# Routing and the experts in one block, with the slot table made in two parts

## The chip, the cores and the metric

The kernel runs on one core of a Trainium2 chip. The metric is the device time of one execution in microseconds (us). Before the change the median of three runs is 1528.02 us (1527.62 to 1536.1); the execution that the profiler recorded took 1526.51 us.

## What is computed

The input is 32 graphs of 256 nodes with 128 features, and one adjacency matrix for each. Two layers follow each other, each of them a graph network and then a feed-forward network. The change touches only the last of the four parts, a mixture of eight experts:

```python
shared = gelu(x @ W1s + b1s) @ W2s + b2s
rw = softmax(x @ Wr);  topw, topi = top_k(rw, 2);  topw = topw / sum(topw)
h = gelu(einsum('bsd,edf->bsef', x, W1p) + b1p)        # 8 experts, 128 -> 512
priv = einsum('bsef,efd->bsed', h, W2p) + b2p          # 512 -> 128
routed = sum over the two chosen experts of topw * priv
```

Each of the 8192 tokens needs only its two best experts.

## The kernel before

The program is a row of blocks. At the end of a block all engines wait for each other, and then each jumps to its code of the next block. The last three are `route`, `experts` and `combine`.

**`route`** (line 1214) sweeps over the 32 graphs, with a body for each engine that handles several graphs at different stages in one step. VectorE (DVE) norms a graph, picks the two best experts of each token and works out to which row of the DRAM table `rows_in` each token goes: each expert owns a region, and a running count `carry` of the tokens given to each expert so far places the next ones. TensorE (PE) makes the router's logits, the counts (`d_pc`) and the shared expert (`d_ph`, `d_py`); ScalarE (ACT) does its gelu. GpSimd (POOL) scatters the normed rows to `rows_in`, four indirect transfers for each graph (L1370). In the last steps DVE also adds a bias to all experts' biases at once (L1415).

After the sweep DVE makes the **slot table** (L1530 to L1550) in a chain of small steps, each of which waits for the one before: 72 slots of 256 rows cover all experts' rows, and for each slot the table holds the expert (`slot_e`) and the first row in `rows_in` (`slot_row`). Each expert's last slot is partly empty, so SP and ACT write padding rows behind each expert's last row (`pad`, L1305 to L1311). POOL waits at the end for all its scatters.

**`experts`** (line 1626) sweeps over the 72 slots. SP reads `slot_row` into a register and gathers the slot's 256 rows (`e_xg`, L1681). PE transposes them (`e_px`), multiplies with the first weights (`e_ph`, L1772; "hidden" below) and, two steps later, with the second (`e_py`, L1764; "product"). DVE copies the expert's first weights to a fixed place (L1700), moves the transposed rows to SBUF (L1702), keeps the rows' target numbers (L1710) and adds the bias to the product (L1696). ACT does the gelu (L1742), and POOL scatters the result to `rows_out` (L1724). PE, ACT and DVE read the slot's expert from `slot_e` into a register (L1671). Two buffers of each kind alternate: SP may gather a slot only when the slot two before it has been transposed and its target numbers kept (L1679, L1680).

**`combine`** reads `rows_out` back, weighs and adds.

In one PE step of `experts` stand the transposes of slot s, the product of slot s-3 and the hidden product of slot s-1.

Of the kernel before, what the change touches and what calls it, by code (L numbers as in the profile page):

```python
# [13 lines left out]
P = 128  # L14
# [37 lines left out]
def sweep(eng, depth, body, units=GRAPHS, tail=None):  # L52


    first = (depth + 3) // 2 * 2

    def peeled(i):
        return lambda lag: graph(i - lag) if 0 <= i - lag < units else None

    for i in range(first):  # L60
        body(peeled(i))
    with eng.Fori(first // 2, units // 2) as j:
# [12 lines left out]
def sweep4(eng, depth, body, units=GRAPHS, start=0):  # L75


    first = (depth + 7) // 4 * 4
    peeled = peeled4

    for i in range(start, first):
        body(peeled(i))
    with eng.Fori(first // 4, units // 4) as j:
        for q in range(4):
            body(lambda lag: (2 * j + (q - lag) // 2, (q - lag) % 2, (q - lag) % 4, j + (q - lag) // 4))
    for i in range(units, units + depth):
        body(peeled(i))

# [1122 lines left out]
ROW = D + 1  # L1211


def route(nc, outer, X, ident, mhalf, lneps, weights, slot_e, slot_row, rows_in, route_weights, weights_in, expert_weights, expert_weights_in, d):


    with ExitStack() as ctx:
# [50 lines left out]
        taken_slots = sb("d_taken_slots", [1, EXPERTS])  # L1268
        end = sb("d_end", [1, EXPERTS])
        skip = sb("d_skip", [1, EXPERTS])  # L1270
# [9 lines left out]
        p_c = bank("d_pc")  # L1280

        consts, table, padded, spare_rows = (sem(n) for n in ("d_consts", "d_table", "d_padded", "d_spare_rows"))
# [21 lines left out]
        def pad(eng, experts):  # L1304

            eng.wait_ge(table, 3)
            for e in experts:
                r = eng.value_load(last[0:1, e:e + 1], min_val=0, max_val=ROWS - SLOT)
                eng.dma_start(rows_in[bass.ds(r, SLOT), :].rearrange("(t p) d -> p t d", p=P),
                              padding[:, e * TILES:(e + 1) * TILES, :]).then_inc(padded, 16)  # L1310
            eng.wait_ge(padded, 16 * EXPERTS)  # L1311

        with nc.Block() as block:
            @block.sync
            def _(sp):
# [7 lines left out]
                sp.wait_ge(consts, 11)  # L1323
                sp.wait_ge(table, 1)
# [4 lines left out]
                pad(sp, range(0, EXPERTS, 2))  # L1329

            @block.gpsimd
            def _(pool):
# [19 lines left out]
                def late_constants():  # L1352
# [4 lines left out]
                    assert n == 11  # L1357
# [19 lines left out]
                for q in range(4):  # L1377
                    pool.wait_ge(scattered[q], 16 * 4 * (GRAPHS // 4))

            @block.vector  # L1380
            def _(dve):
# [29 lines left out]
                def body(at):  # L1411
# [6 lines left out]
                    if g3 and isinstance(pair(g3), int) and number(g3) == 4:  # L1418
                        dve.wait_ge(consts, 11)
                        dve.tensor_copy(padding[:, :, D:ROW].bitcast(I32), dump[:, :].unsqueeze(2)).then_inc(table, 1)  # L1420
# [96 lines left out]
                sweep4(dve, 8, body)  # L1517

                n = 1

                def step(ins):
                    nonlocal n
                    ins.then_inc(table, 1)
                    n += 1
                    dve.wait_ge(table, n)

                taken = carry[0]
                dve.wait_ge(placed, count(graph(GRAPHS - 1), 8))

                step(dve.tensor_tensor(lastf[:, :], taken[0:1, :], start8[0:1, 0, :], ALU.add))  # L1530
                step(dve.tensor_copy(last[:, :], lastf[:, :]))

                step(dve.tensor_tensor(over[:, :, :], taken[0:1, :].unsqueeze(2).to_broadcast([1, EXPERTS, MOST]), multiples[:, :, :], ALU.is_gt))
                step(dve.tensor_reduce(taken_slots[:, :], over[:, :, :], AX.X, ALU.add))
                step(dve.tensor_copy(end[:, :], taken_slots[:, :]))
                for e in range(1, EXPERTS):
                    step(dve.tensor_tensor(end[:, e:e + 1], end[:, e - 1:e], taken_slots[:, e:e + 1], ALU.add))

                step(dve.tensor_scalar(skip[:, :], taken_slots[:, :], -float(SLOT), float(REGION), ALU.mult, ALU.add))
                step(dve.tensor_scalar(rowsf[:, :], slot[:, :], float(SLOT), None, ALU.mult))  # L1540

                wide = [1, SLOTS, EXPERTS]
                step(dve.tensor_tensor(past[:, :, :], slot[:, :].unsqueeze(2).to_broadcast(wide), end[:, :].unsqueeze(1).to_broadcast(wide), ALU.is_ge))

                step(dve.tensor_reduce(slotf[:, :], past[:, :, 0:EXPERTS - 1], AX.X, ALU.add))
                step(dve.tensor_tensor(past[:, :, :], past[:, :, :], skip[:, :].unsqueeze(1).to_broadcast(wide), ALU.mult))
                step(dve.tensor_reduce(skipped[:, :], past[:, :, :], AX.X, ALU.add))
                step(dve.tensor_tensor(rowsf[:, :], rowsf[:, :], skipped[:, :], ALU.add))
                step(dve.tensor_copy(slot_row[:, :, :].rearrange("a j b -> a (j b)"), rowsf[:, :]))
                step(dve.tensor_copy(slot_e[:, :, :].rearrange("a j b -> a (j b)"), slotf[:, :]))  # L1550

            @block.scalar
            def _(act):
# [21 lines left out]
                pad(act, range(1, EXPERTS, 2))  # L1575

            @block.tensor
            def _(pe):
# [38 lines left out]
                sweep4(pe, 7, body)  # L1617

# [5 lines left out]


def experts(nc, outer, ident, slot_e, slot_row, rows_in, rows_out, expert_weights, weights_in):

    with ExitStack() as ctx:
        def sb(name, shape, dt=F32):
            return ctx.enter_context(nc.sbuf_tensor(name, shape, dt))  # L1630

        def two(name, shape, dt=F32):
            return [sb(name + "0", shape, dt), sb(name + "1", shape, dt)]

        def bank(name):
            return ctx.enter_context(nc.psum_tensor(name, [P, 512], F32))

        def sem(name):
            return outer.enter_context(nc.semaphore(name))

        W1, b1, W2, b2 = expert_weights
        xg = two("e_xg", [P, TILES, ROW])
        xT = two("e_xT", [P, NODES])
        W1_here = two("e_W1_here", [P, FF])
        hT = two("e_hT", [P, 4, NODES])
        y = two("e_y", [P, TILES, D])

        to0 = two("e_to0", [P, TILES], I32)
        to1 = two("e_to1", [P, TILES], I32)
        to2 = two("e_to2", [P, TILES], I32)  # L1650
        waited = two("e_waited", [P, 1])
        p_x = bank("e_px")
        p_h = [[bank(f"e_ph{q}{k}") for k in range(2)] for q in range(2)]
        p_y = [bank("e_py0"), bank("e_py1")]

        rows_here = [sem("e_rows_here0"), sem("e_rows_here1")]
        scattered = [sem("e_scattered0"), sem("e_scattered1")]
        relay = sem("e_relay")
        x_turned = sem("e_x_turned")
        x_sb = sem("e_x_sb")  # L1660
        W1_ready = sem("e_W1_ready")
        hidden = sem("e_hidden")
        gelu = sem("e_gelu")
        product = sem("e_product")
        result = sem("e_result")
        kept = sem("e_kept")
        moved = sem("e_moved")
        aimed = sem("e_aimed")

        def expert(eng, s):  # L1670
            return eng.value_load(one(slot_e[0:1, bass.ds(pair(s), 1), par(s):par(s) + 1]), min_val=0, max_val=EXPERTS - 1)  # L1671

        with nc.Block() as block:
            @block.sync
            def _(sp):
                def body(at):
                    if s := at(0):
                        sp.wait_ge(kept, count(s, 1, back=2))
                        sp.wait_ge(x_turned, count(s, 1, back=2))  # L1679
                        r = sp.value_load(one(slot_row[0:1, bass.ds(pair(s), 1), par(s):par(s) + 1]), min_val=0, max_val=ROWS - SLOT)  # L1680
                        sp.dma_start(xg[par(s)][:, :, :], rows_in[bass.ds(r, SLOT), :].rearrange("(t p) d -> p t d", p=P)).then_inc(rows_here[par(s)], 16)  # L1681

                sweep(sp, 0, body, SLOTS)

            @block.vector
            def _(dve):
                dve.wait_ge(weights_in, 64)

                def body(at):
                    if s := at(5):  # L1690
                        dve.wait_ge(scattered[par(s)], 16 * TILES * pair(s))
                        dve.wait_ge(moved, count(s, 1))
                        dve.tensor_copy(to2[par(s)][:, :], to1[par(s)][:, :]).then_inc(aimed, 1)
                        e = expert(dve, s)
                        dve.wait_ge(product, count(s, 1))
# [238 lines left out]
```

## Time and profile before

| | us |
|---|---|
| median of three runs | 1528.02 |
| the profiled execution | 1526.51 |
| span of the trace, first to last instruction | 1524.7 |
| graph network and feed-forward parts, up to about | 995 |
| `route`, about | 995 to 1189 |
| `experts`, about | 1193 to 1474 |
| `combine`, about | 1478 to 1525 |

A row of a timeline gives the start, the time that the instructions took, engine, line, what is written and read, how many there were, and in brackets how long the engine was idle before and which instruction released it. A row of the windows gives busy time and number of instructions of each engine, the granted TensorE clock as a share of full speed, and the share and rate of the DMA engines. PEld is the load of weights into TensorE, and SPq the issue of transfers on SP.

### The profile page before, as it was taken

The page shows a single profiled execution, that of the slowest core. Times are in us where ns is not written, and L with a number is a line of the kernel's source. Part 1 is how long each engine was busy: PE and PEld are TensorE (multiplying, and loading weights), DVE is VectorE, ACT ScalarE, POOL GpSimd, SP SyncE. Part 2 cuts the span into 40 slices and gives each one's busy share as a digit, 9 for nine tenths or more (in the row PEclk, how much of TensorE's full clock was granted, in tenths as well). Part 3 has the DMA queues.
Part 4 walks back from the last instruction along what each step waited for, and adds up shares of the span by engine and source line. Part 5 has one row for each costly group of instructions (what it writes and reads, how often), then busy time and mean ns, then how long its engine had stood idle before and what let it go on. Part 6 is the DMA issues. An engine that isn't in the chain of part 4 may idle for free. (4 is left out here: it accounts for less than half of the span.)

```text
span 1524.7 us, 40165 instructions
## 1 busy us (share of the span) xinstructions
PE 1358.6 (89%) x9480; PEld 1166.4 (76%) x9481; DVE 1112.3 (73%) x4475; ACT 1007.9 (66%) x2901; POOL 562.5 (37%) x871
## 2 busy tenths in 40 slices
PE   5999979999689999999999999969998699999950
PEld 2777769999558877777787888868887599999940
DVE  5999965666699998989898999667787344444426
ACT  3666646666489999999999999835554244444434
POOL 5787721113221111211111110037778355555530
PEclk9999999999889999999999999979999799999985
DMA  6333210000111111110111110043112322222227
GB/s 232 114 90 96 76 46 2 0 0 1 35 33 25 26 28 29 35 28 25 26 25 26 25 28 16 1 151 80 50 50 62 68 71 69 71 72 69 71 89 275
DMA packets 75952, 88.28 MB, mean 58 GB/s; under 512 B 10294, under 2 KB 56246, under 8 KB 75702
## 3 DMA queue, kind: packets, MB, share of 16 engines
q1 hardware_dynamic: 63782, 63.21, 14.9%
q0 software_dynamic: 8704, 17.91, 3.8%
q10 hardware_dynamic: 3344, 5.90, 1.1%
q14 instruction: 91, 0.75, 0.2%
q8 instruction: 31, 0.51, 0.1%
HBM read 56.50 MB, written 24.20 MB: 53 GB/s over the span
## 5 line engine op out<-in xcount | busy, mean ns | idle before, releaser
L1143 PE MATMUL c_po<-c_V,big 128*128 128x128 f32 x2048 | 275.6, 278 | 4.7 <-DVE c_z L940 2.1
L1045 ACT ACTIVATE big<-big,c_shift 128x256 f32<-128x256 f32 x512 | 259.0, 516 | 0.0
L1143 PEld LDWEIGHTS c_po<-c_V,big 128*128 128x128 f32 x2048 | 248.6, 192 | 13.2 <-DVE c_z L940 7.1
L1742 ACT ACTIVATE e_hT<-e_ph,e_b 128x256 f32<-128x256 f32 x288 | 120.5, 470 | 170.9 <-PE e_ph L1772 169.2
L909 DVE CUSTOM_DVE_ANT_0 big<-c_pk,c_mask 128x256 f32<-128x256 f32 x512 | 206.6, 415 | 5.5 <-PEq L481 5.2
L940 DVE SCALAR_TENSOR_TENSOR c_z<-c_po,c_inv,c_z 128x128 f32<-128x128 f32 x448 | 155.6, 347 | 46.2 <-ACT big L1045 17.9
L916 DVE SCALAR_TENSOR_TENSOR big<-big 128x512 f32<-128x512 f32 x256 | 171.2, 678 | 2.3 <-PE c_pk L1101 1.3
L1031 ACT COPY big<-c_pe 128x512 f32<-128x512 f32 x256 | 148.8, 582 | 33.7 <-PE c_pe L108 32.5
L1004 POOL TENSOR_TENSOR c_ve<-c_mv,lneps 128x2 f32<-128x2 f32 x32 | 15.9, 498 | 405.0 <-DVE c_mv L966 405.0
L1724 POOL DMA_INDIRECT rows_out<-e_y,e_to x144 | 140.0, 972 | 57.4 <-issue 57.4
L108 PE MATMUL c_pe<-ident,big 128*128 128x128 f32 x1024 | 153.6, 273 | 0.0
L1764 PE MATMUL e_py<-e_W,e_hT 128*128 x1152 | 140.5, 275 | 0.2 <-issue 0.2
L1772 PE MATMUL e_ph<-e_xT,e_W_here 128*128 128x256 f32 x576 | 138.3, 384 | 0.0
L1370 POOL DMA_INDIRECT rows_in<-d_pay,d_row x128 | 124.4, 972 | 35.5 <-issue 28.8
L1764 PEld LDWEIGHTS e_py<-e_W,e_hT 128*128 128x128 f32 x1152 | 134.5, 192 | 0.5 <-issue 0.4
L1111 PE MATMUL c_pv<-c_values_w,c_fT 128*128 128x512 f32 x256 | 132.9, 601 | 0.0
L1101 PE MATMUL c_pk<-c_head_keys,c_queriesT 128*128 128x256 bf16 x512 | 101.1, 281 | 28.9 <-DVE c_top L909 21.0
L108 PEld LDWEIGHTS c_pe<-ident,big 128*128 128x128 f32 x1024 | 118.4, 141 | 7.1 <-issue 1.9
L1101 PEld LDWEIGHTS c_pk<-c_head_keys,c_queriesT 128*128 128x128 bf16 x512 | 43.3, 99 | 102.6 <-DVE c_top L909 66.0
L1772 PEld LDWEIGHTS e_ph<-e_xT,e_W_here 128*128 128x128 f32 x576 | 105.6, 194 | 11.4
L1045 ACT ACTIVATION_READ_ACCUMULATOR big<-big,c_shift 128x1 f32 x512 | 103.7, 203 | 0.0
L1700 DVE COPY e_W_here<-e_W 128x512 f32 x72 | 30.8, 427 | 94.8 <-PE e_ph L1772 84.9
(228 smaller groups left out, 2852.1 us busy)
## 6 DMA issues: line engine op xcount, KB each, us to landing
e_xg<-rows_in SPq DMA_DIRECT2D x72, 129.0 KB
a_AT<-in_adjT SPq DMA_DIRECT2D x32, 256.0 KB, 2.7
big<-in_WrT SPq DMA_DIRECT2D x32, 256.0 KB, 2.6
c_AN<-in_adj SPq DMA_DIRECT2D x32, 256.0 KB, 2.7
f_y<-rows_out SPq DMA_DIRECT2D x16, 512.0 KB, 4.9
X<-in_x SPq DMA_DIRECT2D x8, 512.0 KB, 4.0
out<-X ACTq DMA_DIRECT2D x8, 512.0 KB, 3.8
c_queriesT<-c_qkT SPq DMA_DIRECT2D x32, 96.0 KB
```

Source lines behind the costliest of these rows:

```text
L108: return nc.tensor.transpose(out, in_, ident)
L909: dve.tensor_tensor_reduce(self.L[par(g)][:, t, h, :], self.p_k[h % 2][:, t * NODES:(t + 1) * NODES], self.mask[par(g)][:, t, :], 1.0, -3. ...
L916: dve.scalar_tensor_tensor(out=e, in0=e, scalar=LEAK, in1=e, op0=ALU.mult, op1=ALU.max).then_inc(self.leaky, 1)
L940: dve.scalar_tensor_tensor(out=self.z[par(g)][:, t * D:(t + 1) * D], in0=self.p_o[i % 2][:, c:c + D], scalar=self.inv[par(g)][:, n:n + 1], ...
L1031: act.copy(self.ET[w % 2][:, :], self.p_e[w % 2][:, :]).then_inc(self.e_sb, 1)
L1045: act.activation(self.E[par(g)][:, t, h, :], self.L[par(g)][:, t, h, :], ACT.Exp, bias=self.shift[par(g)][:, n:n + 1], accum_out=self.tota ...
L1101: mm = self.nc.tensor.matmul(self.p_k[h % 2][:, t * NODES:(t + 1) * NODES], self.queriesT[par(g)][:, h, t * P:(t + 1) * P], self.head_keys ...
L1111: self.nc.tensor.matmul(self.p_v[:, :], self.fT[phase(g)][:, (u // 2) * P:(u // 2 + 1) * P], self.values_w[:, (u % 2) * 512:(u % 2 + 1) * ...
L1143: mm = self.nc.tensor.matmul(self.p_o[i % 2][:, c:c + D], self.ET[w % 2][:, (2 * k + m) * P:(2 * k + m + 1) * P], self.V[par(g)][:, m, n % ...
L1724: pool.indirect_dma_start(out=rows_out, out_offset=bass.IndirectOffsetOnAxis(ap=to2[par(s)][:, t:t + 1], axis=0), in_=y[par(s)][:, t, :], ...
L1764: mm = nc.tensor.matmul(p_y[par(s)][:, t * D:(t + 1) * D], hT[par(s)][:, f, t * P:(t + 1) * P], one(W2[:, bass.ds(e, 1), f * D:(f + 1) * D ...
L1772: mm = nc.tensor.matmul(p_h[par(s)][f // 2][:, (f % 2) * NODES:(f % 2 + 1) * NODES], W1_here[par(s)][:, f * P:(f + 1) * P], xT[par(s)][:, ...
```

## The change

`route` and `experts` become one block. The function `experts` turns into a class `Experts` whose five methods (`sync`, `vector`, `gpsimd`, `scalar`, `tensor`) each hold the old body of one engine; `route` calls them behind its own sweeps. The expert part takes over `route`'s PSUM banks, with one bank added (`d_pfree`).

The slot table is made in two parts. The **early table** has 40 slots and is worked out from the counts after 25 graphs: only slots that are full by then are taken, so they need no padding. Its 15 steps stand in five pieces behind DVE's steps 33 to 37 of `route`'s sweep. The **late table** has the other 32 slots; its 24 steps stand in eight pieces behind DVE's first eight expert steps. SP waits for the scatters of the first 25 graphs and for the early table, gathers slots 0 to 39, writes the eight paddings between the gathers of slots 8 to 15, and before slot 40 waits for all scatters, the paddings and the late table. Running sums over the experts become a product with a triangle and a reduction, in place of a chain of seven additions. ACT writes no padding any more, and reads the slot's expert behind its wait for the hidden product, no longer ahead of it. PE waits before its first expert step until `route`'s last additions are done.

The diff's core (the moved bodies are left out where nothing in them changes):

```diff
+EARLY_GRAPHS = 25
+EARLY = 40
+EARLY_STEPS = 15
+TABLE_STEPS = 24
+class Experts:
...
+    def sync(self, sp):
+        def body(s):
+            sp.wait_ge(self.kept, count(s, 1, back=2))
+            sp.wait_ge(self.x_turned, count(s, 1, back=2))
...
+        sweep(dve, 5, body, SLOTS, head=head)
...
+            if s := at(3):
+                act.wait_ge(self.product, count(s, 1, back=2))
+                act.wait_ge(self.hidden, count(s, 2, 1))
+                e = self.expert(act, s)
...
+        p_free = bank("d_pfree")
...
+        after = Experts(nc, outer, ctx, ident, slot_e, slot_row, rows_in, rows_out, expert_weights, expert_weights_in,
+                        p_x, [p_h, [p_free, p_r]], p_y)
...
-                pad(sp, range(0, EXPERTS, 2))
+
+                for q in range(4):
+                    sp.wait_ge(scattered[q], 16 * 4 * ((EARLY_GRAPHS - q + 3) // 4))
+                sp.wait_ge(early_table, EARLY_STEPS)
+                gather = after.sync(sp)
+                for i in range(2 * EXPERTS):
+                    gather(graph(i))
+                    if i >= EXPERTS:
+                        if i == EXPERTS:
+                            sp.wait_ge(table, 2)
+                        pad(sp, i - EXPERTS)
+                with sp.Fori(EXPERTS, EARLY // 2) as j:
...
+                for q in range(4):
+                    sp.wait_ge(scattered[q], 16 * 4 * (GRAPHS // 4))
+                sp.wait_ge(padded, 16 * EXPERTS)
+                sp.wait_ge(table, TABLE_STEPS)
...
                 sweep4(pool, 7, body)
-                for q in range(4):
-                    pool.wait_ge(scattered[q], 16 * 4 * (GRAPHS // 4))
+                after.gpsimd(pool)
...
+                def early():
+                    step(early_table, dve.tensor_scalar(counts[:, :], carry[EARLY_GRAPHS % 2][0:1, :], -float(SLOT), None, ALU.add))
+                    step(early_table, dve.tensor_tensor(over[:, :, :], counts[:, :].unsqueeze(2).to_broadcast([1, EXPERTS, MOST]), multiples[:, :, :], ALU.is_ge))
+                    step(early_table, dve.tensor_reduce(taken_slots[:, :], over[:, :, :], AX.X, ALU.add))
+                    yield
...
+                    yield from places(early_table, 0, EARLY, None)
...
+                    yield from places(table, EARLY, SLOTS - EARLY, bound[:, 0:1])
+                early_steps, late_steps = early(), late()
+                sweep4(dve, 8, body, tail=lambda k: next(early_steps, None))
...
+                after.vector(dve, lambda i: next(late_steps, None))
...
                 sweep4(act, 6, body)
-                pad(act, range(1, EXPERTS, 2))
+                after.scalar(act)
...
                 sweep4(pe, 7, body)
+                pe.wait_ge(x_sb, GRAPHS)
+                pe.wait_ge(gelu, 4 * GRAPHS)
+                pe.wait_ge(added, GRAPHS)
+                pe.wait_ge(picked, 8 * GRAPHS)
+                after.tensor(pe)
```

How instructions move, at three places. **DVE, where the routing sweep ends.** Before, the whole table, the block's end and then the first slot (`e_W_here` is the copy of the first weights, `e_xT` that of the transposed rows):

```order
L1545 TENSOR_REDUCE d_slotf<-d_past 1x72
L1546 TENSOR_TENSOR d_past<-d_past,d_skip 1x576
L1547 TENSOR_REDUCE d_skipped<-d_past 1x72
L1548 TENSOR_TENSOR d_rowsf<-d_rowsf,d_skipped 1x72
L1549 CAST slot_row<-d_rowsf 1x72
L1550 CAST slot_e<-d_slotf 1x72
L1313 UNCONDITIONAL_BRANCH
L1685 UNCONDITIONAL_BRANCH
L1671 TENSOR_LOAD slot_e
```

In the changed kernel, from the last addition of the routing on:

```order
L1614 TENSOR_TENSOR X<-X,d_py 128x256
L1748 TENSOR_TENSOR d_lastf<-d_carry,d_start 1x8
L1749 CAST d_last<-d_lastf 1x8
L1750 MEMSET d_bound 1x1
L1265 TENSOR_LOAD slot_e
L1265 ISA x2
L1290 ISA
L1290 COPY e_W_here<-e_W 128x512
L1292 COPY e_xT<-d_px 128x256
L1300 COPY e_to<-e_xg 128x2
L1752 MEMSET d_done 1x1
L1753 TENSOR_SCALAR d_bound<-d_end 1x8
```

Three small steps instead of the whole table stand ahead of the first slot, and the two branches at the block's end are gone.

**DVE, at graph 25 in the routing's tail** (`e_b` is the bias of all experts, `d_counts` the first step of the early table). Before:

```order
L1505 TENSOR_TENSOR d_both<-d_hot 128x16
L1510 COPY d_pay<-d_target 128x2 x2
L1415 TENSOR_TENSOR e_b<-e_b,d_b 128x2048
L1423 TENSOR_TENSOR d_carry<-d_carry,d_pc 128x8
L1424 TENSOR_TENSOR d_rank<-d_pc,d_start 128x16
```

Now:

```order
L1686 TENSOR_TENSOR d_both<-d_hot 128x16
L1691 COPY d_pay<-d_target 128x2 x2
L1734 TENSOR_SCALAR d_counts<-d_carry 1x8
L1735 TENSOR_TENSOR d_over<-d_counts,d_multiples 1x256
L1736 TENSOR_REDUCE d_taken_slots<-d_over 1x8
L1596 TENSOR_TENSOR e_b<-e_b,d_b 128x2048
L1604 TENSOR_TENSOR d_carry<-d_carry,d_pc 128x8
```

Three steps of the early table stand ahead of the large bias addition.

**ACT, at the first slots, with the waits.** Before:

```order
L1671 TENSOR_LOAD slot_e [waits e_weights_in]
L1671 ISA x2
L1742 ISA [waits e_hidden,e_product]
L1742 ACTIVATE e_hT<-e_ph,e_b 128x256
L1742 ISA
```

Now:

```order
L1265 TENSOR_LOAD slot_e [waits e_hidden,e_product,e_weights_in]
L1265 ISA x2
L1331 ISA
L1331 ACTIVATE e_hT<-d_ph,e_b 128x256
L1331 ISA
```

The load of the expert's number now comes behind the wait for the hidden product, between it and the gelu.

## Rows read from the trace of the kernel before

**Rows 1.** Windows, steady slots: length, busy PE PEld DVE ACT POOL, clock, DMA share, GB/s

```profile
1200.00:1300.00 100.00, 100.00 (x687) 92.90 (x686) 42.89 (x160) 45.18 (x108) 53.39 (x75) 0.99 0.25 69
```

**Rows 2.** Timeline of PE from the routing's last product to the steady slots

```profile
1174.50 2.05 PE L1606 MATMUL d_py<-d_W,d_hT 128*128 128x128 f32 x16 [0.58 <-ACT d_hT L1569]
1195.72 0.66 PE L108 MATMUL e_px<-ident,e_xg 128*128 128x128 f32 x2 [19.17 <-DMA e_xg<-rows_in]
1197.86 3.62 PE L1772 MATMUL e_ph<-e_xT,e_W_here 128*128 128x256 f32 x8
...
1203.90 1.95 PE L1764 MATMUL e_py<-e_W,e_hT 128*128 x16
1205.69 1.89 PE L1772 MATMUL e_ph<-e_xT,e_W_here 128*128 128x256 f32 x8
...
1207.64 1.95 PE L1764 MATMUL e_py<-e_W,e_hT 128*128 x16
```

**Rows 3.** Timeline of DVE and ACT at the same seam

```profile
1176.59 0.42 DVE L1433 TENSOR_TENSOR X<-X,d_py 128x256 f32<-128x256 f32 x1 [1.04 <-PE d_py L1606]
...
1177.31 0.41 DVE L1533 TENSOR_TENSOR d_over<-d_carry,d_multiples 1x256 f32<-1x256 f32 x1
1177.75 0.41 DVE L1534 TENSOR_REDUCE d_taken_slots<-d_over 1x8 f32<-1x256 f32 x1
...
1183.83 0.18 DVE L1550 CAST slot_e<-d_slotf 1x72 int32<-1x72 f32 x1
...
1196.42 0.42 DVE L1702 COPY e_xT<-e_px 128x256 f32<-128x256 f32 x1 [2.46 <-PE e_px L108]
1196.76 0.16 DVE L1710 COPY e_to<-e_xg 128x2 int32<-128x2 int32 x1
1197.27 0.43 DVE L1700 COPY e_W_here<-e_W 128x512 f32 x1 [0.35 <-issue]
...
1206.91 1.65 ACT L1742 ACTIVATE e_hT<-e_ph,e_b 128x256 f32<-128x256 f32 x4 [2.09 <-PE e_ph L1772]
```

**Rows 4.** Timeline of SP: issue of the gathers of slots 0 and 2

```profile
1193.50 0.42 SPq L1681 DMA_DIRECT2D e_xg<-rows_in  x1
...
1197.76 0.38 SPq L1681 DMA_DIRECT2D e_xg<-rows_in  x1
```

**Rows 5.** Page, DMA issues: KB of each, median us to landing

```profile
rows_in<-d_padding SPq DMA_DIRECT2D x4, 129.0 KB, 5.4
```

**Rows 6.** Timeline of DVE and PEld in the routing's tail

```profile
1149.74 2.29 DVE L1415 TENSOR_TENSOR e_b<-e_b,d_b 128x2048 f32<-128x2048 f32 x1
...
1154.60 0.30 PEld L1587 LDWEIGHTS d_pc<-d_both,d_upper 128*128 128x128 f32 x2 [0.53 <-DVE d_both L1505]
...
1155.26 0.16 DVE L1423 TENSOR_TENSOR d_carry<-d_carry,d_pc 128x8 f32<-128x8 f32 x1 [0.41 <-PE d_pc L1588]
...
1159.83 0.16 DVE L1423 TENSOR_TENSOR d_carry<-d_carry,d_pc 128x8 f32<-128x8 f32 x1 [1.08 <-PE d_pc L1588]
```

**Rows 7.** Windows of 2 us around two idle stretches of PE in the routing

```profile
1086.00:1088.00 2.00, 0.65 (x6) 0.66 (x7) 1.25 (x8) 0.70 (x3) 1.52 (x4) 1.00 0.10 33
...
1090.00:1092.00 2.00, 2.00 (x9) 1.82 (x9) 1.73 (x12) 0.00 (x0) 1.51 (x4) 0.50 0.16 54
1108.00:1110.00 2.00, 0.39 (x5) 0.36 (x5) 1.26 (x9) 0.98 (x4) 1.60 (x2) 1.00 0.20 66
1110.00:1112.00 2.00, 2.00 (x20) 2.00 (x20) 1.35 (x14) 0.98 (x3) 1.39 (x3) 1.00 0.10 33
```

**Rows 8.** Timeline of POOL

```profile
1149.81 2.26 POOL L1366 TENSOR_TENSOR d_waited<-ident 128x1 f32<-128x1 f32 x1
...
1180.60 1.30 POOL L1370 DMA_INDIRECT rows_in<-d_pay,d_row  x1 [0.30 <-issue]
...
1187.60 0.96 POOL L1370 DMA_INDIRECT rows_in<-d_pay,d_row  x1 [0.30 <-issue]
```

**Rows 9.** Line 1671, load of a slot's expert number: ns min/median/max, first and last start

```profile
L1671 ACTq TENSOR_LOAD <-slot_e x19: 274/278/287, 1230.6 to 1297.8; - x19
```

More of the change, by code:

```diff
@@ L72, in peeled4, with sweep4 @@
     return lambda lag: (*graph(i - lag), (i - lag) % 4, (i - lag) // 4) if 0 <= i - lag < units else None
-def sweep4(eng, depth, body, units=GRAPHS, start=0):
+def sweep4(eng, depth, body, units=GRAPHS, start=0, tail=None):
     first = (depth + 7) // 4 * 4
@@ L87, in sweep4 @@
         body(peeled(i))
+        if tail:
+            tail(i - units)
 def phase(g):
@@ L1268, in route @@
         taken_slots = sb("d_taken_slots", [1, EXPERTS])
+        upto = sb("d_upto", [1, EXPERTS, EXPERTS])
+        counts = sb("d_counts", [1, EXPERTS])
         end = sb("d_end", [1, EXPERTS])
+        sums = sb("d_sums", [1, EXPERTS, EXPERTS])
+        bound = sb("d_bound", [1, EXPERTS + 1])
+        done = sb("d_done", [1, EXPERTS + 1])
+        rest = sb("d_rest", [1, EXPERTS])
         skip = sb("d_skip", [1, EXPERTS])
@@ L1302, in route, with pad @@
         weighed = sem("d_weighed")
[L1304 to L1311, printed above, removed]
+        def pad(eng, e):
+            r = eng.value_load(last[0:1, e:e + 1], min_val=0, max_val=ROWS - SLOT)
+            eng.dma_start(rows_in[bass.ds(r, SLOT), :].rearrange("(t p) d -> p t d", p=P),
+                          padding[:, e * TILES:(e + 1) * TILES, :]).then_inc(padded, 16)
+        after = Experts(nc, outer, ctx, ident, slot_e, slot_row, rows_in, rows_out, expert_weights, expert_weights_in,
+                        p_x, [p_h, [p_free, p_r]], p_y)
         with nc.Block() as block:
@@ L1328, in _ @@
                 sp.wait_ge(spare_rows, 16 * SPARE_TILES)
-                pad(sp, range(0, EXPERTS, 2))
+                for q in range(4):
[9 more added lines that the diff above has]
+                with sp.Fori(EXPERTS, EARLY // 2) as j:
+                    for q in (0, 1):
+                        gather((j, q))
+                for q in range(4):
+                    sp.wait_ge(scattered[q], 16 * 4 * (GRAPHS // 4))
+                sp.wait_ge(padded, 16 * EXPERTS)
+                sp.wait_ge(table, TABLE_STEPS)
+                with sp.Fori(EARLY // 2, SLOTS // 2) as j:
+                    for q in (0, 1):
+                        gather((j, q))
             @block.gpsimd
@@ L1531, in _ @@
[L1531 to L1550, printed above, removed]
+                made = {early_table: 0, table: 0}
@@ new lines, in step, with places @@
+                def step(signal, ins):
+                    ins.then_inc(signal, 1)
+                    made[signal] += 1
+                    dve.wait_ge(signal, made[signal])
+                def places(signal, first, slots, base):
+                    wide = [1, slots, EXPERTS]
+                    n = slice(0, slots)
+                    own = slice(first, first + slots)
+                    step(signal, dve.tensor_tensor(past[:, n, :], slot[:, n].unsqueeze(2).to_broadcast(wide), end[:, :].unsqueeze(1).to_broadcast(wide), ALU.is_ge))
+                    step(signal, dve.tensor_reduce(slotf[:, n], past[:, n, 0:EXPERTS - 1], AX.X, ALU.add))
+                    step(signal, dve.tensor_tensor(past[:, n, :], past[:, n, :], skip[:, :].unsqueeze(1).to_broadcast(wide), ALU.mult))
+                    yield
+                    step(signal, dve.tensor_reduce(skipped[:, n], past[:, n, :], AX.X, ALU.add))
+                    step(signal, dve.tensor_scalar(rowsf[:, n], slot[:, n], float(SLOT), None, ALU.mult))
+                    step(signal, dve.tensor_tensor(rowsf[:, n], rowsf[:, n], skipped[:, n], ALU.add))
+                    yield
+                    if base is not None:
+                        step(signal, dve.tensor_tensor(rowsf[:, n], rowsf[:, n], base.to_broadcast([1, slots]), ALU.add))
+                    step(signal, dve.tensor_copy(slot_row[:, :, :].rearrange("a j b -> a (j b)")[:, own], rowsf[:, n]))
+                    step(signal, dve.tensor_copy(slot_e[:, :, :].rearrange("a j b -> a (j b)")[:, own], slotf[:, n]))
```

305 lines of the change are left out of this document (156 added, 149 removed).

## The prediction

> **What bounds the kernel now.** I read the windows by stage first, to see which engine fills each stage. In the steady expert slots TensorE is busy all the time, at full clock, while VectorE works 43% of it, ScalarE 45% and GpSimd 53% [rows 1]. A slot costs 3.74 us, the distance of two products [rows 2]. Then I read the timeline of TensorE across the seam between routing and experts. The routing's last product ends at 1174.50 + 2.05 = 1176.55 us, the first transposes of a slot start at 1195.72, after 19.17 us of idleness, and the first product of an expert at 1203.90 [rows 2]. After that product the pipeline is steady, so whatever moves it moves the end of the kernel by as much: 72 slots and the combining behind it are the same before and after. The question is where the first product lands.
>
> Next, the other engines at the seam, to see what fills the 19 us. VectorE makes the table from the end of its last addition, 1176.59 + 0.42 = 1177.01, to 1183.83 + 0.18 = 1184.01 [rows 3]. GpSimd issues its last scatter until 1187.60 + 0.96 = 1188.56 [rows 8]. The first gather is issued at 1193.50 [rows 4], some 5 us after that, which is the landing of the scatter and the paddings and the end of a block. Table, scatters and block end thus stand one behind the other, and the change takes all three out from between.
>
> **The change, part by part**, on the clock of the trace before.
>
> *The fill of the expert pipeline.* The early table is finished in the routing's tail, so the gathers of slots 0 and 1 land before they are wanted, and TensorE's first transposes wait only for the last addition, 1177.01. VectorE then does three small late-table steps. A step costs its own time and little more: the reduction starts 0.44 after the comparison, which takes 0.41 [rows 3], so a step of 0.16 costs 0.2 and three cost 0.6, until 1177.6. Then 0.35 for reading the expert's number (the idle time ahead of the weight copy, [rows 3]), 0.43 for the copy, until 1178.4, and 0.42 for the transposed rows, until 1178.8. The target numbers are kept 0.34 + 0.16 after that last copy starts, at 1178.9. The hidden product of slot 0 runs from about 1179.2 to 1181.1, with 1.89 at full clock [rows 2].
>
> TensorE's order puts the transposes of slot 2 ahead of the hidden product of slot 1, and slot 2 can be gathered only when slot 0's numbers are kept. Before, the issue came 1197.76 - (1196.76 + 0.16) = 0.84 later [rows 3, 4], and a gather landed 1195.72 - 1193.50 = 2.22 after its issue [rows 2, 4]. So slot 2 is there at 1178.9 + 0.84 + 2.22 = 1182.0. Its transposes take about 0.3 (half of the 0.66 that they took at the low clock), the hidden product of slot 1 starts at 1182.3, and the product of slot 0 comes 1207.64 - 1205.69 = 1.95 after that start [rows 2]: at 1184.3. ScalarE's gelu of slot 0 is ready by then, even with the load of 0.28 in front of it [rows 9]: 1179.2 + 1.22 (1206.91 - 1205.69, [rows 2, 3]) + 0.35, as VectorE's load with its arithmetic takes, + 1.65 = 1182.4. Against 1203.90 this saves **19.6 us**.
>
> *The early table in the routing's tail.* Its 15 steps lie on VectorE. The first piece stands ahead of the bias addition of 2.29 us at 1149.74 [rows 6], the one place of the tail where TensorE waits for VectorE: it had 0.53 of idleness after it [rows 6]. Two wide steps of 0.44 and a small one of 0.2 come on top in full, **1.1 us**. The second piece, four small steps or 0.8, meets 0.41 of idle VectorE time, and the remainder goes into the 1.08 of the next step [rows 6]; pieces three to five find that idleness too, at 1.3, 0.9 and 0.4 with 40 slots instead of 72 in the wide steps. I cost them at nothing; if that cover were gone, up to 1 us of the third piece would show.
>
> *The late table.* 24 steps, some 7 us of VectorE, in eight slots. VectorE is idle 57% of a slot, 2.1 us [rows 1], and the largest piece is three wide steps, 1.3 us. Nothing on the path.
>
> *The paddings.* Eight writes move from SP and ACT into SP's queue, one behind each of the gathers of slots 8 to 15. A gather has two slots of time, 7.5 us, for its 0.84 + 2.22 and VectorE's part, so even the 5.4 that a padding took to land when eight were issued at once [rows 5] hardly fills it. Nothing.
>
> *GpSimd.* It is busy until 1188.56, and the result of slot 0 comes at about 1184.3 + 2 = 1186.3. It starts 2.3 late, but per slot it works 53% of the time [rows 1] and catches up. Nothing, unless it falls further back (second rival).
>
> *ScalarE's load* behind the wait: 0.28 [rows 9] against about 2.09 of idle time in each slot [rows 3]. Nothing.
>
> *TensorE's clock.* Before, the first hidden product ran at the lower level and took 3.62 instead of 1.89 [rows 2]; that loss of 1.73 is inside the 19.6 gained. Whether it comes back is not shown. Between 1176.55 and 1182.3 TensorE would have pauses of 0.6, about 1 and about 1 us between short work. In the routing a window of 2 us in which TensorE worked for only 0.65 was followed by a drop to a granted clock of 0.50, which is 1.2 GHz [rows 7]; one with only 0.39, twenty microseconds later, was not [rows 7]. So the cost lies between 0 and 1.73 for each drop, and there are two places, the fill and the pause at graph 25 that grows from 0.53 to 1.6. I take one drop, **1.7 us**.
>
> Sum: 19.6 - 1.1 - 1.7 = **16.8 us**. Against the profiled execution, 1526.51, that gives 1509.7. The median of the three runs lies 1.5 above that execution, and the changed kernel will be given by its median, so I forecast 1528.0 - 16.8 = **1511 us**.
>
> **The rivals.**
>
> *First: the gather of slot 2 is slow.* It now travels beside GpSimd's last scatters, where before it found the DMA engines quiet. If it needed the padding's 5.4 [rows 5] instead of 2.2, the first product would come 3.2 later: 16.8 - 3.2 = 13.6, or 1514. For it: slots 2 and 3 are the only gathers without slack. Against: in the steady slots gathers and scatters run together at a DMA share of 0.25 [rows 1] and TensorE never waits.
>
> *Second: GpSimd falls behind.* During the bias addition of 2.29 a GpSimd instruction on a single column took 2.26 [rows 6, 8]: it was held for all of it. The change puts weight copies and table steps beside GpSimd's last scatters, four copies of 0.43 and some 2.8 of steps. Held for all of it, GpSimd would be free at 1193.1, its first scatter would land at about 1193.1 + 2 x 1.26 + 2.2 = 1197.8, and VectorE, which wants it for the result of slot 2 at 1184.3 + 2 x 3.74 + 2 = 1193.8, would stand 4 us, of which 2.1 are idle time anyway: 2 us lost, 1513. Against: a scatter's issue took 1.30 instead of 0.96 beside the old table's wide steps [rows 8], a third more and no full stop, which would give 1.5 us and no loss. The Trainium skill has the strict form of this (page "SBUF — State Buffer", section "SBUF: two separate sides"): VectorE and GpSimd share a pair of ports under an exclusive lock, and GpSimd cannot write the descriptors of its transfers meanwhile. By that rule this rival happens; the row of 2.26 agrees with it, the row of 1.30 only in part.
>
> *Third: the early gathers are not early,* because SP's waits fire late. Then slot 0 would be gathered only after 1177, its transposes would come at about 1180.2 and all behind 2.5 later: 14.3 saved, 1513.7. Against: graph 24's scatter is issued before 1149.81, where GpSimd turns to graph 25 [rows 8], and the early table's last piece stands three routing steps ahead of the end.
>
> *Fourth, on the other side: ScalarE becomes the bound,* since each gelu now waits for a register load that used to run ahead of it. The load costs nothing up to 2.09, the idle time of a slot [rows 3]; beyond that each 0.1 costs 7 us over 72 slots, and from about 2.3 the whole gain is gone. At 2.6 the kernel would take 1511 + 72 x 0.5 = 1547. Against: 274 to 287 ns in all 19 loads of the window [rows 9].
>
> **How the numbers follow.** Forecast with none, one or two drops of the clock, 0.75; first rival 0.10; second 0.08; third 0.03; fourth 0.04. The low end of the range is the 19.6 without any cost, taken from the profiled execution: 1506.9, rounded down to 1506. The high end is two drops and the slow gather: 19.6 - 1.1 - 3.5 - 3.2 = 11.8 under the median, 1516.2, rounded up to 1516.5. That leaves out the fourth rival and little else. One per cent of the median is 15.3 us, which is about what can be told from no change, so faster by over 1% means below 1512.7. The forecast lies there, but for a small part with two drops that a little of the slow cases on the right side outweighs: 0.76. First to third rival give 0.20 within 1%, the fourth 0.04.
>
> **What would show it.** In the profile of the changed kernel: TensorE's pause between the routing's last product and the first transposes under 2 us instead of 19; the first expert product within 8 to 12 us of the routing's last (27.35 before); slots still 3.74 us apart, from the first on; the pause of TensorE at graph 25 about 1 us longer; VectorE's late steps ending by slot 8 without TensorE waiting. I am wrong if the slots run further apart than before, if TensorE waits for the gathers of slots 2 and 3 for over 3 us, or if VectorE waits for scatters in the first ten slots.

## The result, and the profile after

The changed kernel takes 1510.67 us (median of four executions, 1510.46 to 1515.46), the kernel before 1527.82 in the same job. The ratio is 0.9889, with a 95% interval of 0.9858 to 0.9921. The execution that was profiled took 1510.48, with a span of 1508.6. The forecast was 1511.

First TensorE (PE), from the pause that the prediction calls the one at graph 25, in the routing's tail, to the steady slots. These rows of its timeline, and the one of its weight loads (PEld), answer to [rows 2, 6]:

```profile
1154.84 0.30 PEld L1811 LDWEIGHTS d_pc<-d_both,d_upper 128*128 128x128 f32 x2 [1.55 <-DVE d_both L1686]
1155.92 2.95 PE L1830 MATMUL d_py<-d_W,d_hT 128*128 128x128 f32 x16
1158.66 2.68 PE L1837 MATMUL d_ph<-d_xT,d_W 128*128 128x256 f32 x8
...
1176.40 2.05 PE L1830 MATMUL d_py<-d_W,d_hT 128*128 128x128 f32 x16 [0.58 <-ACT d_hT L1793]
1179.11 0.41 PE L112 MATMUL d_px<-ident,e_xg 128*128 128x128 f32 x2 [0.67 <-issue]
1181.26 0.66 PE L112 MATMUL d_px<-ident,e_xg 128*128 128x128 f32 x2 [1.73 <-DVE e_xT L1292]
1181.71 3.10 PE L1360 MATMUL d_ph<-e_xT,e_W_here 128*128 128x256 f32 x8
1184.82 0.20 PEld L112 LDWEIGHTS d_px<-ident,e_xg 128*128 128x128 f32 x2 [0.41 <-DMA e_xg<-rows_in]
...
1187.49 2.05 PE L1352 MATMUL d_py<-e_W,e_hT 128*128 x16 [0.28 <-issue]
...
1191.33 1.95 PE L1352 MATMUL d_py<-e_W,e_hT 128*128 x16
...
1195.06 1.95 PE L1352 MATMUL d_py<-e_W,e_hT 128*128 x16
```

The routing's last product ends at 1176.40 + 2.05 = 1178.45, and the first expert product starts 9.04 us later, where it took 27.35 [rows 2]. From then on a product comes every 3.73 us (1191.33, 1195.06) without a pause. In the tail the pause at graph 25 has grown from 0.53 to 1.55 (idle time of the weight loads; between PE's products it is 1.15), and the two groups behind it take 2.95 and 2.68 instead of 2.05 and 1.89. The windows of 2 us name the reason: the granted clock, third column from the right, falls to 0.50, which is 1.2 GHz. It falls a second time in the fill.

```profile
1158.00:1160.00 2.00, 2.00 (x9) 1.73 (x8) 1.91 (x9) 0.00 (x0) 1.39 (x3) 0.50 0.10 33
1182.00:1184.00 2.00, 2.00 (x6) 1.55 (x6) 1.56 (x5) 0.00 (x0) 1.54 (x3) 0.50 0.46 91
```

What VectorE (DVE) does in the fill, and when SP issues the gather of slot 2 (both timelines; [rows 3, 4] before):

```profile
1178.49 0.42 DVE L1614 TENSOR_TENSOR X<-X,d_py 128x256 f32<-128x256 f32 x1 [0.98 <-PE d_py L1830]
1178.82 0.15 DVE L1748 TENSOR_TENSOR d_lastf<-d_carry,d_start 1x8 f32<-1x8 f32 x1
...
1179.32 0.06 DVE L1750 MEMSET d_bound<- 1x1 f32 x1
1180.19 0.60 DVE L1290 COPY e_W_here<-e_W 128x512 f32 x1 [0.81 <-DVE d_bound L1750]
1180.71 0.41 DVE L1292 COPY e_xT<-d_px 128x256 f32<-128x256 f32 x1
1181.03 0.15 DVE L1300 COPY e_to<-e_xg 128x2 int32<-128x2 int32 x1
```

```profile
1181.92 0.37 SPq L1272 DMA_DIRECT2D e_xg<-rows_in  x1
```

The three table steps take 0.56, and then VectorE sits idle for 0.81 while it reads the expert's number. Only after that come the copies, and the one at 1181.03 is what SP waits for: the gather goes out at 1181.92 and PE has its rows at 1184.82, 2.90 later (the weight load of the transposes waits 0.41 for them).

### The profile page after: what moved, and what is told of

It is laid out like the page before. It is cut to its first block and busy times, and to the rows that moved or that the text cites. A ratio compares the mean times of both kernels' runs of the same rounds, so it can differ in the third digit from the quotient of the medians.

```text
span 1508.6 us, 40179 instructions
## 1 busy us (share of the span) xinstructions
PE 1356.5 (90%) x9480; PEld 1164.3 (77%) x9481; DVE 1115.2 (74%) x4493; ACT 999.9 (66%) x2901; POOL 562.5 (37%) x872
## 5 line engine op out<-in xcount | busy, mean ns | idle before, releaser
L1352 PE MATMUL d_py<-e_W,e_hT 128*128 x1152 | 140.6, 275 | 0.8 <-issue 0.8
L1352 PEld LDWEIGHTS d_py<-e_W,e_hT 128*128 128x128 f32 x1152 | 134.5, 192 | 1.3 <-issue 1.2
L1331 ACT ACTIVATE e_hT<-d_ph,e_b 128x256 f32<-128x256 f32 x144 | 56.4, 474 | 84.9 <-PE d_ph L1360 84.9
L1793 ACT ACTIVATE d_hT<-d_ph,d_b 128x256 f32<-128x256 f32 x128 | 53.1, 470 | 66.9 <-PE d_ph L1837 66.2
L513 DVE COPY b_W_here<-big 128x512 f32 x128 | 54.6, 427 | 51.1 <-issue 48.1
```

The costliest lines, as they stand in the source:

```text
L1352: mm = self.nc.tensor.matmul(self.p_y[par(s)][:, t * D:(t + 1) * D], self.hT[par(s)][:, f, t * P:(t + 1) * P], one(self.W2[:, bass.ds(e, 1 ...
```

## The experiments

Chips differ by some us, so each time is compared with runs on the same chip, most often of the kernel before, and lengths are read inside each trace. The most useful length is from the end of the routing's last product to the start of the first expert product, called the fill below: 9.04 in the changed kernel.

**Start late.** In SP's code:

```diff
-sp.wait_ge(scattered[q], 16 * 4 * ((EARLY_GRAPHS - q + 3) // 4))
+sp.wait_ge(scattered[q], 16 * 4 * (GRAPHS // 4))
```

> The changed kernel, but SP waits for the scatters of all 32 graphs before gather 0 (it waited for 25); early table and everything else stay. Theory (the gain is the early start: gathers and fill run under routing's last graphs and POOL's backlog): POOL's last scatter ends at 1187.0, about 2 us to land, gather 0 at about 1189.7, and 8.4 us from the first transposition to the first expert product as now, so that product at about 1200.6 instead of 1187.5, PE pause at the seam about 16 to 20 us, time about 1523.5 (1510.5 + 13). Rival (the gain is the fusion itself: no block boundary and no table chain after the sweep): the time stays within 3 us of the changed kernel, 1510.5 to 1513.5.

Measured: 1521.92, ratio to before 0.9979 (0.9969 to 0.9988). Timelines of PE, and of POOL's last scatter and SP's first gather:

```profile
1154.88 0.40 PE L1811 MATMUL d_pc<-d_both,d_upper 128*128 128x16 f32 x2 [1.17 <-DVE d_both L1686]
...
1174.79 2.05 PE L1830 MATMUL d_py<-d_W,d_hT 128*128 128x128 f32 x16 [0.58 <-ACT d_hT L1793]
1190.58 0.66 PE L112 MATMUL d_px<-ident,e_xg 128*128 128x128 f32 x2 [13.74 <-DMA e_xg<-rows_in]
...
1197.88 2.05 PE L1352 MATMUL d_py<-e_W,e_hT 128*128 x16 [0.23 <-issue]
```

```profile
1184.67 0.96 POOL L1552 DMA_INDIRECT rows_in<-d_pay,d_row  x1 [0.31 <-issue]
```

```profile
1188.24 0.41 SPq L1272 DMA_DIRECT2D e_xg<-rows_in  x1
```

The fill is 1197.88 - 1176.84 = 21.04, 12.0 more than in the changed kernel, where 13 was expected. Of the 17 us that the change brings, fusing the blocks and taking table and paddings out of the way leave only 2.8 (1524.7 to 1521.92). The early start is the rest. The trace shows most of the 2.8 at the first gather: it goes out 1188.24 - 1185.63 = 2.61 behind the end of the last scatter's issue, and in the kernel before 1193.50 - 1188.56 = 4.94 behind it [rows 4, 8].

**Fuse only.** As the run before it, and the eight paddings are written and waited for ahead of gather 0, no longer between the gathers:

```diff
+sp.wait_ge(table, 2)
+for e in range(EXPERTS):
+    pad(sp, e)
+sp.wait_ge(padded, 16 * EXPERTS)
 gather = after.sync(sp)
```

> As e1, and SP also writes all eight paddings and waits for them before gather 0, as the kernel before did: one block, but nothing of the early order left. Theory: 8 register loads and issues on one queue at about 0.7 us and 2 us to land put gather 0 at about 1197 and the first expert product at about 1207: time about 1530, no better than before (1527.6), so fusing alone is worth nothing. Rival (fusion itself is worth most of the 17 us): below 1518.

Measured: 1532.6, ratio 1.0049 (1.0032 to 1.0066), slower than before. SP's timeline shows the paddings (eight issues within 9.08 us) and the first gathers:

```profile
1189.37 9.08 SPq L1468 DMA_DIRECT2D rows_in<-d_padding  x8
1200.98 1.61 SPq L1272 DMA_DIRECT2D e_xg<-rows_in  x2
```

An issue with its register load is one every 1.2 to 1.3 us, where I had put 0.7, so the first gather came 4 us later than expected. The kernel before shows the same price, four issues in 4.22:

```profile
1178.35 4.22 SPq L1309 DMA_DIRECT2D rows_in<-d_padding  x4
```

The rival, that fusion is worth most of the 17 us, falls with the 2.8 of the run before it. But that fusing alone is worth nothing is not shown, since this run is not the kernel before in one block: there SP and ACT wrote four paddings each from 1178.35 on, while POOL still scattered until 1188.56 [rows 8]; here all eight stand on one queue behind the last scatter. What the run shows is the price of the paddings in that place, 1532.6 - 1521.92 = 10.7 us. For the fusion the 2.8 of the run before it is the nearest number, with table and paddings off the path.

**The bias addition out of the way.** It is cut in halves that go behind the table pieces of the fifth and sixth tail step:

```diff
-dve.tensor_tensor(b2e[:, :, :], b2e[:, :, :], ...)      # ahead of graph 25's step
+if k in (4, 5):                                         # in the tail, k = i - 32
+    half = slice(4 * (k - 4), 4 * (k - 3))
+    dve.tensor_tensor(b2e[:, half, :], b2e[:, half, :], ...)
```

> The changed kernel, with the bias addition (2.29 us on VectorE ahead of the step that PE waits for at graph 25) cut in halves of about 1.15 us, each at the end of a later tail step, where VectorE now idles 1.73 and 2.10 us. Theory (the PE pause of 1.15 us there and the clock drop behind it, 1.71 us, hang on this addition and the first table piece ahead of it): pause below 0.3 us, granted clock stays at 1.0 in the tail, time about 1507.8 (1510.5 - 1.0 - 1.7). Rival A (the clock drops somewhere in the tail anyway): 1509.5. Rival B (PE waits there for something else, as POOL's descriptor writing): 1510.5.

Measured: 1506.15, ratio 0.9882 (0.9865 to 0.9898). Times cannot separate this from the changed kernel's 0.9889, so it ran once more beside that kernel:

> e3 again, beside the changed kernel on one chip. Theory: 1.15 us below it where its clock holds in the tail, 2.9 where it drops. Rival (the pause was hidden anyway): within 0.5 us.

> The changed kernel once more, unedited, as the one that the next three are measured against on this chip. Both theories: ratio to the kernel before 0.989, seam as before (9.0 us from routing's last product to the first expert product). The clock in the tail is open: of five profiles with a PE pause of about 1.15 us at graph 25, three showed products of 2.5 to 3.1 us behind it and one did not (the fifth had the pause filled).

Measured on that chip: the changed kernel 1508.26 (1506.77 to 1510.6), the split 1507.2 (1504.9 to 1507.89). The executions overlap, and the medians lie only 1.1 apart, so time alone does not settle it; the traces do. I measure from the PE step ahead of the pause, at its first product, to the first expert product. In the changed kernel that is 38.63 us (1149.25 to 1187.88), with the split 35.68 (1149.16 to 1184.84). PE of the changed kernel, then of the split:

```profile
1149.25 0.40 PE L1811 MATMUL d_pc<-d_both,d_upper 128*128 128x16 f32 x2 [0.18 <-DVE d_both L1686]
...
1187.88 2.05 PE L1352 MATMUL d_py<-e_W,e_hT 128*128 x16 [0.38 <-issue]
```

```profile
1149.16 0.40 PE L1815 MATMUL d_pc<-d_both,d_upper 128*128 128x16 f32 x2 [0.16 <-DVE d_both L1683]
...
1154.94 2.05 PE L1834 MATMUL d_py<-d_W,d_hT 128*128 128x128 f32 x16
...
1173.77 2.05 PE L1834 MATMUL d_py<-d_W,d_hT 128*128 128x128 f32 x16 [0.58 <-ACT d_hT L1797]
...
1178.82 3.23 PE L1360 MATMUL d_ph<-e_xT,e_W_here 128*128 128x256 f32 x8
...
1184.84 2.05 PE L1352 MATMUL d_py<-e_W,e_hT 128*128 x16 [0.63 <-issue]
```

Pause and low clock are gone from the tail, 2.95 us, and the fill is 9.02 in both. By the traces the rivals fall.

**PE kept busy.** Four products that nobody reads. By the condition in the code they stand behind the hidden products of graph 26, one step ahead of the pause and not right in front of it:

```diff
+if not at(0) and (g := at(1)) and number(g) == GRAPHS - 1:
+    for k in range(4):
+        nc.tensor.matmul(p_free[:, 0:NODES], W1[:, 0:P], xT[0][:, :], start=True, stop=True)
```

> The changed kernel, with 4 products of 128x256 whose result nobody reads (about 0.95 us) put on PE behind the hidden products of graph 26, where PE now pauses 1.15 us for VectorE. Theory (the drop to the lower clock after it comes from PE's pause): the pause shrinks to about 0.2 us, the next 24 products take 2.05 and 1.89 us instead of 2.95 and 2.68, time about 1508.8 (-1.7). Rival (the drop has another cause): products stay at 2.95 and 2.68, time 1510.5.

Measured: 1506.44, ratio 0.9877 (0.986 to 0.9893), which time cannot separate from the changed kernel's 0.9889 either. The profiled execution took 1515.06, the other four 1505.82 to 1507.0; what it lost lies ahead of these rows of PE, from the four products to the two groups behind the place of the pause:

```profile
1155.54 1.89 PE L1842 MATMUL d_pfree<-d_xT,d_W 128*128 128x256 f32 x8
...
1160.11 1.89 PE L1837 MATMUL d_ph<-d_xT,d_W 128*128 128x256 f32 x8
1162.03 0.39 PE L1811 MATMUL d_pc<-d_both,d_upper 128*128 128x16 f32 x2
...
1163.11 2.03 PE L1830 MATMUL d_py<-d_W,d_hT 128*128 128x128 f32 x16
1164.98 1.89 PE L1837 MATMUL d_ph<-d_xT,d_W 128*128 128x256 f32 x8
```

The four products are eight instructions and 1.89 us, twice what I had put. They make PE later by more than the pause was long: PE ends the next hidden products at 1160.11 + 1.89 = 1162.00 and goes on at 1162.03. The pause is covered, and the groups behind it take 2.03 and 1.89: the clock holds. Over all twelve profiles of the changed kernel and its edits: with the pause the granted clock fell in seven (the changed kernel twice, fusion only, the two with the fill edited and the two with loads on ScalarE) and held in one (starting late); without it, it held in all four. So the pause brings the drop, but not every time, and what decides I can't say.

**The fill.** VectorE copies the target rows of slots 0 and 1 first, which lets go of their buffers, and the late table starts at slot step 3; to end in step 7 as before, steps 5 to 7 carry two pieces each:

```diff
+if (s := at(1)) and is_first(s):
+    keep(s)                          # rows_here, moved; to0 <- xg; kept
 if s := at(5):
...
+for _ in range((0, 0, 0, 1, 1, 2, 2, 2)[i]):
+    next(late_steps, None)
```

> The changed kernel, with the eight late-table pieces moved from VectorE's slot steps 0 to 7 to steps 3 to 7, and with the copy of the target rows of slots 0 and 1 (which releases their gather buffers) put ahead of the copies of W1 and xT in their steps. Theory (VectorE's steps lengthen the fill): the copy of W1 for slot 0 starts at about 1179.5 instead of 1180.19, gather of slot 2 is issued at about 1180.3 instead of 1181.92, first expert product about 1.6 us earlier, time about 1508.9. Rival (the fill is bound by the gathers of slots 2 and 3 or by PE at the lower clock): 1510 to 1510.5.

Measured: 1509.76, ratio 0.9888 (0.9871 to 0.9904): no gain in time. The trace shows one, and a loss. PE, and VectorE's last late steps:

```profile
1177.24 2.05 PE L1842 MATMUL d_py<-d_W,d_hT 128*128 128x128 f32 x16 [0.58 <-ACT d_hT L1805]
...
1186.19 2.05 PE L1360 MATMUL d_py<-e_W,e_hT 128*128 x16 [0.38 <-issue]
...
1205.96 2.05 PE L1360 MATMUL d_py<-e_W,e_hT 128*128 x16 [0.61 <-ACT e_hT L1339]
```

```profile
1200.20 0.40 DVE L1724 TENSOR_REDUCE d_skipped<-d_past 1x32 f32<-1x256 f32 x1
...
1201.47 0.41 DVE L1731 CAST slot_e<-d_slotf 1x32 int32<-1x32 f32 x1
```

The fill is 6.90, 2.14 shorter, half a microsecond more than expected. But two pieces together, 1200.20 to 1201.88, are more than a slot of VectorE can hide: VectorE's next copy of transposed rows comes late, PE's transposes wait 0.41 for it at 1204.91, PE pauses once more at 1205.96, and from the first to the last expert product the kernel takes 1450.76 - 1186.19 = 264.57, where the changed kernel takes 1451.01 - 1187.49 = 263.52. So I spread them, with four more slot steps written out for VectorE:

```diff
+first = max(peel, (depth + 3) // 2 * 2)                  # peel = 12
+after.vector(dve, lambda i: next(late_steps, None) if i >= 3 else None)
```

> As e5 (target rows of slots 0 and 1 copied first), but the eight late-table pieces go one each to VectorE's slot steps 3 to 10 instead of three of them doubled up in steps 5 to 7. Theory (e5 won 2.1 us in the fill and lost 1.05 in slots 5 to 8, where PE paused 0.61 us behind pieces of 1.5 to 2 us): fill 6.9 us as in e5, no PE pause behind it, 2.1 us below the changed kernel on this chip. Rival (e5's loss in the slots has another cause, or the fill's gain is given back at the end by the scatters): within 1 us of the changed kernel.

Measured: 1507.0 (1504.01 to 1508.89), on the chip where the changed kernel takes 1508.26. The fill is 7.17 (1179.58 to 1186.75), 1.85 shorter than the changed kernel's 9.02 on that chip, and the way from the first to the last product is 263.42 again. The loss is gone. In time the medians lie 1.3 apart, where 2.1 was expected, and the executions overlap, so the gain is read from the trace.

**Both.**

> e3 and e8 together. Theory (tail and fill are separate places on PE's path): below the changed kernel by 1.15 (pause) + 2.1 (fill) = 3.3 us, and by 1.7 more in executions where the changed kernel's clock drops in the tail: 3.3 to 5.0. Rival (the gains overlap): no better than the better of the two alone, 2 to 3 us.

Measured: 1503.89 (1503.01 to 1505.2), ratio to before 0.987 (0.9854 to 0.9887), on the same chip as the last three. Its slowest execution is faster than the changed kernel's fastest, 1506.77. PE:

```profile
1148.43 0.40 PE L1823 MATMUL d_pc<-d_both,d_upper 128*128 128x16 f32 x2 [0.17 <-DVE d_both L1691]
...
1173.05 2.05 PE L1842 MATMUL d_py<-d_W,d_hT 128*128 128x128 f32 x16 [0.58 <-ACT d_hT L1805]
...
1182.08 2.05 PE L1360 MATMUL d_py<-e_W,e_hT 128*128 x16 [0.43 <-issue]
```

From the step ahead of the pause (1148.43) to the first expert product it is 33.65, against 38.63: 4.98 saved in the trace, 4.4 in the medians. The gains add, and this is the fastest kernel by its median, on this chip and by the ratio to before.

**Loads on ScalarE (ACT).** The fourth rival of the prediction set a point from which ScalarE would be the bound. More loads whose value nobody uses put it there:

```diff
+for _ in range(4):        # then 10
+    self.expert(act, s)
 e = self.expert(act, s)
```

> The changed kernel, with 4 more register loads of the expert's number on ScalarE in each of the 72 slots, beside the one it has. Theory (a load costs about 0.28 us and ScalarE has 1.8 us to spare in a slot of 3.74): slots stay at 3.73 to 3.74 us, time within 0.5 us of 1510.5. Rival (ScalarE is at its bound or the load is 2 us or more): slots of 4 us or more, above 1525.

> As e6 with 10 more loads. Theory: ScalarE needs 1.65 + 11 x 0.28 = 4.73 us a slot and is the bound, 0.99 us x 72 = 71 us more, about 1582. Rival (loads run ahead under the activations, or cost under 0.2 us): no change, 1510.5.

Measured: 1545.77 with four more, 1738.37 with ten, both on a chip where the kernel before takes 1526.71. Idle time ahead of the activations, in brackets, in the changed kernel, with four and with ten more:

```profile
1303.18 1.57 ACT L1331 ACTIVATE e_hT<-d_ph,e_b 128x256 f32<-128x256 f32 x4 [2.17 <-PE d_ph L1360]
```

```profile
1298.42 1.57 ACT L1333 ACTIVATE e_hT<-d_ph,e_b 128x256 f32<-128x256 f32 x4 [3.04 <-issue]
1302.15 0.84 ACT L1333 ACTIVATE e_hT<-d_pfree,e_b 128x256 f32<-128x256 f32 x2 [2.16 <-issue]
```

```profile
1299.99 1.57 ACT L1333 ACTIVATE e_hT<-d_ph,e_b 128x256 f32<-128x256 f32 x4 [5.13 <-issue]
1306.96 0.84 ACT L1333 ACTIVATE e_hT<-d_pfree,e_b 128x256 f32<-128x256 f32 x2 [5.41 <-issue]
```

Two slots need 3.04 + 2.16 = 5.20 us of it with five loads each, 10.54 with eleven. Twelve loads more for 5.34 makes 0.44 a load, not the 0.28 of its row [rows 9]; the remainder is the arithmetic that every load carries with it. Five loads need 2.60 on average and are over the bound, where I had left room for six. My theory's price was wrong, and the rival to it in e6 right about the bound, not about the load. The prediction's threshold was good: it gave 1547 for a delay of 2.6.

## Why the prediction was right

The profiled executions differ by 1526.51 - 1510.48 = 16.03 us. The first expert product comes 1203.90 - 1187.49 = 16.41 earlier, and that is made of its terms:

- **The fill**, forecast at 19.6: 27.35 - 9.04 = 18.31. The mechanism is as described, the size off by 1.3, mainly in three places (smaller differences give 0.2 back). VectorE's read of the expert's number costs 0.81 instead of 0.35: it stands behind VectorE's wait for its own table step, and with a copy in that place, in the edit of the fill, it costs 0.47. The gather of slot 2 lands after 2.90 instead of 2.22, and from its landing to the first product it is 2.67 instead of 2.3. The edit of the fill takes 2.14 off. Of that, 1.57 is VectorE's order: the gather goes out 1.90 behind the routing's end (1181.19) instead of 3.47. The remainder is not shown to come from the edit, for its gather also landed sooner, after 2.23, and in the nine profiles in which PE or its weight load waited for that gather it took 2.2 to 3.0.
- **The pause at graph 25**, forecast at -1.1: 1.55 - 0.53 = 1.02, and the split of the bias addition takes it away.
- **The clock**, forecast at -1.7 for one drop: the routing's end stands 23.61 behind the row at the end of the pause (1154.84, before 1154.60), where it stood 21.95 behind it, so -1.66. The run that starts late has the same pause and a clock that held, and there it is 1176.84 - 1154.88 = 21.96: the 1.66 is the clock. There were two drops, but the one in the fill costs next to nothing. The split kernel was profiled twice, with first hidden products of 1.89 and of 3.23 us, and its fill was 8.94 and 9.02: in the execution at full clock PE waits 0.93 behind them for the gather of slot 2, in the other it goes straight on. So the prediction's upper price of 1.73 for a drop fits the tail, and in the fill the drop cost about 0.1.
- **What is not in the sum:** 18.31 - 1.02 - 1.66 = 15.63. The other 0.78 lies ahead of graph 25, in code that the change doesn't touch: the row at the end of the pause comes only 0.24 later although the pause is 1.02 longer. From the first product on the changed kernel loses 0.4 again. So the terms come to 1.2 less than the 16.8, and that the median still lies within 0.4 of the forecast is luck in part: the 0.78, and medians that differ by 17.15 where the profiled executions differ by 16.03.

**Costs put at nothing.** Late table and paddings: slots stay at 3.73 without a pause. That the cover is thin shows where two late pieces in a step cost a microsecond. Early pieces three to five, in the tail: VectorE is idle ahead of every step behind them in the trace, by 0.57 or more.

**The rivals.** The slow gather was slower by 0.7, not by 3.2. GpSimd (POOL) doesn't fall behind: its timeline shows 3.27 us of idleness between the last scatter of the routing and its first instruction for the experts.

```profile
1150.72 2.43 POOL L1552 DMA_INDIRECT rows_in<-d_pay,d_row  x1 [0.30 <-issue]
...
1159.93 1.21 POOL L1552 DMA_INDIRECT rows_in<-d_pay,d_row  x1 [0.31 <-issue]
...
1186.02 1.00 POOL L1552 DMA_INDIRECT rows_in<-d_pay,d_row  x1 [0.31 <-issue]
1190.29 0.19 POOL L1311 TENSOR_TENSOR e_waited<-ident 128x1 f32<-128x1 f32 x1 [3.27 <-issue]
```

A scatter's issue takes about 0.96 elsewhere in the tail, and 2.43 and 1.21 in the first two of these rows. VectorE beside them:

```profile
1150.03 2.29 DVE L1596 TENSOR_TENSOR e_b<-e_b,d_b 128x2048 f32<-128x2048 f32 x1
...
1159.83 0.48 DVE L1714 TENSOR_TENSOR d_past<-d_past,d_skip 1x320 f32<-1x320 f32 x1
```

The Trainium skill (page "SBUF — State Buffer", section "SBUF: two separate sides") says that a VectorE instruction with two SBUF inputs and a GpSimd operation that reads SBUF share a pair of ports under an exclusive lock, and that whichever starts first keeps it for its whole length. Both rows agree: each issue starts while such an instruction runs and ends 0.83 behind it (1153.15 behind 1152.32, 1161.14 behind 1160.31), also beside the step on one partition. The row of 1.30, which the prediction took to agree only in part, does the same: the table step L1543 beside it ended at 1181.06, the issue at 1181.90 [rows 8]. The rival was too dear because it let every copy and step hold GpSimd in full, while an issue beside a step grew by 0.25 here. Nothing hangs on it in this kernel, since GpSimd had time to spare. The early gathers were early, at 1170.73, and ScalarE was not the bound.

## What to carry to other kernels

Price a seam by the first instruction of the next stage that can start and what it waits for, not by the work taken out: fusing the blocks with table and paddings off the path brought 2.8 us, the paddings behind the last scatter cost 10.7, and the early start brought 12 to 14. A register load behind a wait shows its price: VectorE's read took 0.81 behind its own step's wait and 0.47 behind a copy. That it costs nothing ahead of a wait is plausible and was not measured. So look for what stands between a wait and the first real instruction. Work hidden in an engine's idle time must be measured in pieces against the idle time of one step, not in sum.

## What the runs showed of the hardware that I had not expected

- A load of a register lasts 0.28 us by its row, and 0.44 us in a chain of loads on ScalarE.
- A pause of PE of about 1.15 us (between its products) was followed by the granted clock of 0.50, which is 1.2 GHz, in seven executions and not in an eighth; one of 1.46 us in the fill was in one execution of the split kernel and not in the other.
- A product of 128x256 in f32 is two instructions, 0.43 us at the full clock from the start of one to the start of the next (with PE kept busy, four hidden products start at 1153.81, the four behind them at 1155.54).
- A scatter's issue on GpSimd that starts while VectorE runs a step with two SBUF inputs ends 0.83 to 0.84 us behind that step, for steps of 2.29, 0.48 and 0.74 us; without one it takes about 0.96.
